# Full attention: ScalarE alone copies out the projected queries and keys, and a turn's side jobs are placed at other chunks

## The diff under test

ScalarE copies out both banks of every projection. The maxima, and the last row's and the joins' small work, stay with VectorE. The side jobs of a turn are now at chunks 10, 22, 34, 46 (values), 2, 6, 14, 18, 26, 30 (projections), and 38 and 50 (diagonal); in the final turn, which projects nothing, the values are at 2, 6, 10, 14. The last row of a batch is handled in the first turn of the next batch (the final one's in the final turn, shifted by 12 chunks), for which LS and VL have two buffers.

```diff
+        side_full = {**{10 + 12 * j: j for j in range(NVW)}, **{n: NVW + i for i, n in enumerate((2, 6, 14, 18, 26, 30))},
+                     **{38 + 12 * j: DL + j for j in range(NDL)}}
+        side_end = {**{2 + 4 * j: j for j in range(NVW)}, **{38 + 12 * j: DL + j for j in range(NDL)}}
+        side_at = lambda turn: side_full if turn < NTURN - 1 else side_end
...
-        VW_AT = {2 + 3 * j: j for j in range(NVW)}
-        PROJ_AT = {18 + 4 * j: NVW + j for j in range(NPR)}
-        DL_AT = {42 + 4 * j: DL + j for j in range(NDL)}
-        SIDE_AT = {**VW_AT, **PROJ_AT, **DL_AT}
         TURN_AT = {53 + 5 * j: j for j in range(len(G))}
-        LAST_AT = {16 + 8 * j: j for j in range(4)}
-        LAST_OUT_AT = {14: 0, 18: 1, 26: 2, 30: 3, 34: 4, 42: 5}
-        LAST_EXP_AT = 28
+        LAST_AT = {8: 0, 16: 1, 24: 2, 32: 3}
+        LAST_OUT_AT = {4: 0, 10: 1, 18: 2, 20: 3, 26: 4, 34: 5}
+        LAST_EXP_AT = 19
+
+        def of_last(turn, n):
+
+            if turn == NTURN - 1:
+                return B - 1, n - 12
+            return (turn // HP - 1, n) if turn % HP == 0 and turn > 0 else (0, -1)
...
+                    rest = slice(M3 * c + MH, M3 * c + M3)
+                    if i % 2 == 0:
+                        nc.scalar.activation(q[:, par, rest], pP[:, 512:512 + M3 - MH], ACT.Identity, scale=float(D) ** -0.5,
+                                             bias=bq[:, hp, c:c + 1]).then_inc(S["half_out"], 1)
+                    else:
+                        nc.scalar.activation(k[:, par, rest], pP[:, 512:512 + M3 - MH], ACT.Identity, bias=bT[:, hp, c:c + 1]).then_inc(S["half_out"], 1)
...
-                def piece_half(turn, i, pP):
-                    hp, par, c = turn % HP, turn % 2, i // 2
-                    cols = slice(M3 * c + MH, M3 * c + M3)
-                    if i % 2 == 0:
-                        nc.vector.tensor_scalar(q[:, par, cols], pP[:, 512:512 + M3 - MH], float(D) ** -0.5, bq[:, hp, c:c + 1],
-                                                ALU.mult, ALU.add).then_inc(S["half_out"], 1)
-                    else:
-                        nc.vector.tensor_scalar(k[:, par, cols], pP[:, 512:512 + M3 - MH], bT[:, hp, c:c + 1], None, ALU.add).then_inc(S["half_out"], 1)
```

More of the change, by code:

```diff
@@ L594, in stage_attn @@
         kl = r.sb("kl", [128, 2])
-        LS = r.sb("LS", [128, HP, 2, NT + 1])
+        LS = r.sb("LS", [128, 2, HP, 2, NT + 1])
         LE = r.sb("LE", [128, NG, NT + 1])
-        VL = r.sb("VL", [1, HP, 2, 64])
+        VL = r.sb("VL", [1, 2, HP, 2, 64])
         VP = r.sb("VP", [1, NG, 64])
@@ L642, in stage_attn @@
         NSIDE = NVW + NPR + NDL
+        side_full = {**{10 + 12 * j: j for j in range(NVW)}, **{n: NVW + i for i, n in enumerate((2, 6, 14, 18, 26, 30))},
+                     **{38 + 12 * j: DL + j for j in range(NDL)}}
+        side_end = {**{2 + 4 * j: j for j in range(NVW)}, **{38 + 12 * j: DL + j for j in range(NDL)}}
+        side_at = lambda turn: side_full if turn < NTURN - 1 else side_end
         def own(turn, j):
-            return NPR + NSIDE * turn + (j if turn < NTURN - 1 or j < NVW else j - NPR) + 1
-        VW_AT = {2 + 3 * j: j for j in range(NVW)}
-        PROJ_AT = {18 + 4 * j: NVW + j for j in range(NPR)}
-        DL_AT = {42 + 4 * j: DL + j for j in range(NDL)}
-        SIDE_AT = {**VW_AT, **PROJ_AT, **DL_AT}
-        TURN_AT = {53 + 5 * j: j for j in range(len(G))}
-        LAST_AT = {16 + 8 * j: j for j in range(4)}
-        LAST_OUT_AT = {14: 0, 18: 1, 26: 2, 30: 3, 34: 4, 42: 5}
-        LAST_EXP_AT = 28
+            table = side_at(turn)
+            return NPR + NSIDE * turn + [table[n] for n in sorted(table)].index(j) + 1
+        TURN_AT = {53 + 5 * j: j for j in range(len(G))}
+        LAST_AT = {8: 0, 16: 1, 24: 2, 32: 3}
[5 more added lines that the diff above has]
+            return (turn // HP - 1, n) if turn % HP == 0 and turn > 0 else (0, -1)
         JOIN_AT, WEIGHTS_AT, AT_AT = 4, 7, 10
@@ L662, in stage_attn @@
                 jobs.append(("score", turn, n))
-                if n in SIDE_AT and (turn < NTURN - 1 or SIDE_AT[n] not in PROJ_AT.values()):
-                    jobs.append(("side", turn, SIDE_AT[n]))
+                if n in side_at(turn):
+                    jobs.append(("side", turn, side_at(turn)[n]))
                 if n in TURN_AT and turn % HP == 0 and turn > 0:
                     jobs.append(("turn", turn // HP - 1, TURN_AT[n]))
-                if n in LAST_AT and turn % HP == HP - 1:
-                    jobs.append(("last", turn // HP, LAST_AT[n]))
+                of, when = of_last(turn, n)
+                if when in LAST_AT:
+                    jobs.append(("last", of, LAST_AT[when]))
         jobs += [("turn", B - 1, j) for j in range(len(G))]
@@ L746, in _ @@
             def _(pool):
-                nc.gpsimd.memset(LS[:, :, :, NT], -1e30).then_inc(S["zeroed_pool"], 1)
+                nc.gpsimd.memset(LS[:, :, :, :, NT].rearrange("p a c h -> p (a c) h"), -1e30).then_inc(S["zeroed_pool"], 1)
                 pool.wait_ge(S["zeroed_dve"], 6)
@@ L923, in _ @@
                                          mhi[64:128, par, CK * ck + 512:CK * ck + 1024], start=True, stop=True).then_inc(S["scores_ready"], 1)
-                        if n in SIDE_AT and (turn < NTURN - 1 or SIDE_AT[n] not in PROJ_AT.values()):
-                            side(turn, SIDE_AT[n])
+                        if n in side_at(turn):
+                            side(turn, side_at(turn)[n])
                         if n in TURN_AT and hp == 0 and b > 0:
                             turn_columns(b - 1, TURN_AT[n])
-                        if n in LAST_AT and hp == HP - 1:
-                            last_row(b, LAST_AT[n])
+                        of, when = of_last(turn, n)
+                        if when in LAST_AT:
+                            last_row(of, LAST_AT[when])
                 for j in range(len(G)):
@@ L1000, in _ @@
                                              accum_out=SS[0:TT, turn % 2, g, ck:ck + 1]).then_inc(S["exp_done"], 1)
-                        if n in SIDE_AT and (turn < NTURN - 1 or SIDE_AT[n] not in PROJ_AT.values()):
-                            side(turn, SIDE_AT[n])
+                        if n in side_at(turn):
+                            side(turn, side_at(turn)[n])
                         if n == WEIGHTS_AT and turn > 0:
                             weights(turn - 1)
-                        if n == LAST_EXP_AT and turn % HP == HP - 1:
-                            act.wait_ge(S["last_less"], turn // HP + 1)
+                        of, when = of_last(turn, n)
+                        if when == LAST_EXP_AT:
+                            act.wait_ge(S["last_less"], of + 1)
                             nc.scalar.activation(LE[:, :, :], LE[:, :, :], ACT.Exp).then_inc(S["last_exped"], 1)
@@ L1079, in last_scores @@
                     dve.wait_ge(S["side_done"], own(turn, j))
-                    ins = nc.vector.tensor_copy(LS[:, hp, :, 4 * j:4 * j + 4], pP[:, 512:520].rearrange("p (t h) -> p h t", h=2))
+                    ins = nc.vector.tensor_copy(LS[:, turn // HP % 2, hp, :, 4 * j:4 * j + 4], pP[:, 512:520].rearrange("p (t h) -> p h t", h=2))
                     if j == NVW - 1:
-                        nc.vector.tensor_copy(LS[0:1, hp, :, NT], pP[0:1, 520:522])
-                        ins = nc.vector.tensor_copy(VL[:, hp, :, :].rearrange("p h o -> p (h o)"), pP[0:1, 640:768])
+                        nc.vector.tensor_copy(LS[0:1, turn // HP % 2, hp, :, NT], pP[0:1, 520:522])
+                        ins = nc.vector.tensor_copy(VL[:, turn // HP % 2, hp, :, :].rearrange("p h o -> p (h o)"), pP[0:1, 640:768])
                     ins.then_inc(S["last_out"], 1)
@@ L1090, in made @@
                         dve.wait_ge(S["last_made"], 7 * b + n)
-                    scores = LS[:, :, :, :].rearrange("p a h t -> p (a h) t")
+                    scores = LS[:, b % 2, :, :, :].rearrange("p a h t -> p (a h) t")
                     if part == 0:
@@ L1114, in last_row @@
                         wide = la[:, :].rearrange("p (g a) -> p g a", a=1).to_broadcast((1, NG, 64))
-                        made(6, nc.vector.tensor_tensor(VP[:, :, :], VL[:, :, :, :].rearrange("p a h o -> p (a h) o"), wide, ALU.mult))
+                        made(6, nc.vector.tensor_tensor(VP[:, :, :], VL[:, b % 2, :, :, :].rearrange("p a h o -> p (a h) o"), wide, ALU.mult))
                         made(7, nc.vector.tensor_reduce(accl[:, :], VP[:, :, :].rearrange("p g o -> p o g"), AX.X, ALU.add))
@@ L1132, in _ @@
                                                 negate=True).then_inc(S["max_ready"], 1)
[L1133 to L1142, removed]
+                        j = side_at(turn)[n] if n in side_at(turn) else NSIDE
+                        if j < NVW:
+                            last_scores(turn, j)
+                        of, when = of_last(turn, n)
+                        if when in LAST_OUT_AT:
```

(1 more changed line is left out.)

## The program it belongs to

```python
qkv = x @ Wqkv + bqkv
q, k, v = jnp.reshape(qkv, (3, b, n, d, h))
score = jnp.einsum('bnqh,btqh->bnth', q, k) * d ** (-0.5)
attn = jax.nn.softmax(score, axis=1)
av = jnp.einsum('bnnh,bnqh->bnqh', attn, v)      # only the diagonal of attn is used
out = av.reshape(b, n, d * h) @ W0 + b0
```

## The kernel as it stood

| what | value |
|---|---|
| median time (3 runs) | 3755.28 us (3754.47 to 3757.45) |
| the profiled execution | 3758.54 us, span 3756.8 us |
| first and last score chunk's stretch | about 283 to 1600 us |
| VectorE maxima, x1024 | 1183.2 us busy, 1219 ns each |
| ScalarE exponentials, x1024 | 1114.0 us busy, 1088 ns each, and 193 ns to read the sum |
| ScalarE idle ahead of exponentials, waiting for a maximum | 110.0 us, 146 times |
| VectorE idle ahead of maxima, waiting for scores | 82.2 us, 110 times |
| busy in a turn's length without last row or output (366 to 450 us, 84 us) | PE 82.07, DVE 79.46, ACT 80.17 |
| ScalarE idle in such a turn, around the four value jobs | 0.50, 0.49, 0.38, 0.68, 1.00 |
| the same, after the first diagonal job | 0.76 |
| ScalarE idle in a turn with the last row, chunks 13 to 43 | 0.26, 0.23, 1.00, 0.18, 1.02, 0.16, 0.16, 2.16, 0.18, 1.28 |
| ScalarE between two copies of the six projected before turn 0 | 1.72, waiting for TensorE |

### One profiled run, no edit

One profiled execution on the slowest core, in us unless ns is written; L12 is line 12 of the kernel. 1 busy time (PEld: TensorE's weight loads), 2 busy tenths in 40 slices (PEclk: granted clock), 3 DMA queues, 4 the chain that ended last, 5 costly groups with the idle time before them and its releaser, 6 DMA issues. The chain is left out here.

```text
span 3756.8 us, 52174 instructions
## 1 busy us (share of the span) xinstructions
PE 2999.4 (80%) x18466; PEld 1440.6 (38%) x18467; DVE 2563.4 (68%) x4537; ACT 2123.2 (57%) x4316; POOL 681.2 (18%) x677
## 2 busy tenths in 40 slices
PE   4549999999999999965888888849996887671585
PEld 4324433433343344322333333323233764461453
DVE  3629999899999999966877778424442443393596
ACT  2129999899989889954565566613332230220342
POOL 0320111111111111212000000123441000105553
PEclk9979999999999999986899999969998898875898
DMA  2051111111211111112000000153324132370112
GB/s 51 1 129 24 23 23 32 34 23 29 49 34 23 23 34 23 23 31 82 9 7 14 11 10 7 38 116 73 74 63 113 41 67 53 90 167 18 35 31 62
DMA packets 125273, 168.25 MB, mean 45 GB/s; under 512 B 87993, under 2 KB 99642, under 8 KB 117074
## 3 DMA queue, kind: packets, MB, share of 16 engines
q1 hardware_dynamic: 110400, 153.63, 18.2%
q0 software_dynamic: 5248, 5.71, 0.6%
q10 hardware_dynamic: 9393, 5.88, 0.5%
HBM read 86.94 MB, written 40.19 MB: 34 GB/s over the span
## 5 line engine op out<-in xcount | busy, mean ns | idle before, releaser
L1131 DVE TENSOR_REDUCE att_NM<-att_ring 128x1 f32<-128x1024 f32 x1024 | 1183.2, 1219 | 101.9 <-PE att_ring L922 98.9
L999 ACT ACTIVATE att_ring<-att_ring,att_NM 128x1024 f32<-128x1024 f32 x1024 | 1114.0, 1088 | 115.3 <-DVE att_NM L1131 113.9
L920 PE MATMUL att_ring<-att_q,att_k 64*128 64x512 f32 x2048 | 1057.4, 626 | 66.7 <-ACT att_ring L999 35.5
L922 PE MATMUL att_ring<-att_q,att_k 64*128 64x512 f32 x2048 | 1057.5, 627 | 0.0
L920 PEld LDWEIGHTS att_ring<-att_q,att_k 64*128 64x128 f32 x2048 | 332.2, 187 | 686.1 <-ACT att_ring L999 479.5
L1677 DVE TENSOR_REDUCE gqa_NM<-gqa_ring 128x1 f32<-128x512 f32 (+3 forms) x640 | 350.7, 604 | 109.2 <-PE gqa_ring L1475 58.6
L1614 ACT ACTIVATE gqa_PT<-gqa_ring 128x512 f32<-128x512 f32 (+3 forms) x640 | 313.5, 542 | 158.9 <-PE gqa_ring L1498 94.2
L922 PEld LDWEIGHTS att_ring<-att_q,att_k 64*128 64x128 f32 x2048 | 332.0, 187 | 0.0
L2048 DVE TENSOR_TENSOR moe_hh<-moe_sg,moe_p 128x484 f32<-128x484 f32 x204 | 134.4, 659 | 200.1 <-ACT moe_sg L1985 200.1
L1475 PE MATMUL gqa_ring<-gqa_KS,gqa_QS 128*128 128x512 bf16 (+3 forms) x640 | 221.4, 377 | 50.9 <-ACT gqa_PT L1614 17.5
L1498 PE MATMUL gqa_ring<-gqa_QS,gqa_KS 128*128 128x512 bf16 (+3 forms) x640 | 223.2, 362 | 29.2 <-ACT gqa_PT L1614 20.4
(11 more groups left out here) (521 smaller groups left out, 4542.3 us busy)
## 6 DMA issues: line engine op xcount, KB each, us to landing
moe_xw<-route_weights SPq DMA_DIRECT2D x17, 968.0 KB, 7.2
att_k<-att_k SPq DMA_DIRECT2D x32, 512.2 KB, 7.1
att_q<-att_q SPq DMA_DIRECT2D x32, 512.2 KB, 7.8
n_T<-h SPq DMA_DIRECT2D x40, 192.0 KB, 4.2
by_freq<-stu_Yf SPq DMA_DIRECT2D x16, 320.0 KB
stu_YT<-by_freq SPq DMA_DIRECT2D x16, 320.0 KB, 5.4
moe_fs<-x_moe SPq DMA_DIRECT2D x4, 1028.5 KB, 10.5
sel_X<-in_x SPq DMA_DIRECT2D x4, 1024.0 KB
```

The costliest lines, as they stand in the source:

```text
L920: nc.tensor.matmul(to[0:TT, 0:512], lo[0:64, par, TT * t:TT * t + TT], mlo[0:64, par, CK * ck:CK * ck + 512], start=True, stop=True)
L922: nc.tensor.matmul(to[0:TT, 512:1024], hi[64:128, par, TT * t:TT * t + TT], mhi[64:128, par, CK * ck + 512:CK * ck + 1024], start=True, st ...
L999: nc.scalar.activation(to[0:TT, :], to[0:TT, :], ACT.Exp, bias=NM[0:TT, turn % 2, g, ck:ck + 1], accum_out=SS[0:TT, turn % 2, g, ck:ck + 1 ...
L1131: nc.vector.tensor_reduce(NM[0:TT, turn % 2, g, ck:ck + 1], slot("score", turn, n)[0:TT, :], AX.X, ALU.max, negate=True).then_inc(S["max_r ...
```

## Measured

Run time went up by 0.64%.

The changed kernel takes 3779.8 us (median of 4, 3774.2 to 3781.7), the kernel before 3756.1 us in the runs beside it: ratio 1.0064, 95% interval 1.0051 to 1.0076, slower by 24 us. The profiled execution spans 3777.6 us against 3756.8.

The account below looks back on a forecast made before the run. The prediction took ScalarE to set the pace in the attention stage, nearly level with VectorE. Adding 47 us and giving back 13 and 9 made 25 us more, from 3755 to about 3779 us, range 3763 to 3792.

Parts of the forecast that it names:

- the added cost: On ScalarE: 44 us for second copies in 90 projections plus 3 us before the first turn, 47 us added.
- the 22 us that it expected back: ScalarE idle time to be removed: 13 us at the value jobs over 16 turns, 9 us at the last row.
- ScalarE sets the pace, and the second copy adds 0.49 us a projection, 44 us in all.: Attention stage: ScalarE paces wherever neither engine waits; VectorE's hidden half becomes ScalarE work, about 0.49 us for 90 projections.
- 3 us before the first turn.: Six projections before the first turn, standing in line with TensorE: the second copy on ScalarE adds 3 us.
- Spreading the value jobs gives back 0.8 us in each of 16 turns, 13 us.: Four value jobs a turn: of 3.05 us idle, 1.05 above four times 0.50 is removable, some 0.25 stays.
- a freer VectorE doesn't shorten these waits: Value and diagonal jobs: waits of 0.50 and 0.76 us follow from the ring, so VectorE's slack leaves them.
- The last row costs ScalarE half as much behind doubled copies, 9 us.: Last row of a batch: costs ScalarE nearly 6 us; half goes in three batches, 9 us back.
- The output columns' waits stay.: Output columns: ScalarE's waits there remain, with nothing given back.
- The strongest rival: VectorE's 2.9 us slack a turn removes value, diagonal and last-row waits, near 3720 us; faster by over 0.2%: chance 0.12.

## Afterwards

### Why the forecast total held and its terms did not

The main cause of the 24 us is that ScalarE now copies the second half of every projection. With that alone, jobs and last row in their old places, the kernel takes 3781.6 us, 25 us more than before. With the new places alone it takes 3766.5 us, 10 us more. Both together, the change, take 3779.8: once the copies are doubled, the new places neither help nor hurt.

The forecast was 3779 us, but two groups of its terms missed by about the same amount in opposite directions: the added cost was 23 us too high, and of the 22 us that it expected back next to nothing came. That the total came within 1 us is luck.

- *ScalarE sets the pace, and the second copy adds 0.49 us a projection, 44 us in all.* The direction was right, the pace-setter wrong. Both engines showed starts 1.13 us apart and no gap, but only VectorE was at its limit: in the kernel before, 1001 of 1024 exponentials start within 0.06 us of the end of their maximum, and in the changed kernel ScalarE starts exponentials every 1.09 us wherever VectorE is ahead. TensorE's scores were ready 0.88 us before such a maximum, so it wasn't the limit either. The price of a copy was read from such a row too: 0.51 us from copy to exponential was the wait for a maximum. A half costs ScalarE 0.43 us, and each projection 0.81 to 0.83 us instead of 0.48; 15 faster chunks a turn give 0.6 us back. Net 1.4 us a turn, 21 us in 15 turns. The term was twice too large. The Trainium skill, page "Perfetto Trace Analysis", section "Identifying the Most-Contended Engine", takes the highest occupancy as the sign of the bottleneck for these two engines. Here the busy times in the 84 us that hold a plain turn (80.17 us ScalarE, 79.46 VectorE) point to ScalarE, and the pace was VectorE's; the measurement decides. The page "VectorE: DVE Perf Modes", section "The TRN2 errata", again of the Trainium skill, has 172 cycles plus one a column at 1.2 GHz for ScalarE reading PSUM, by which 341 columns would be an estimated 0.43 us; the trace agrees with 0.43.
- *3 us before the first turn.* Measured 2.45: the six projections there start 2.27 us apart before and 2.67 after.
- *Spreading the value jobs gives back 0.8 us in each of 16 turns, 13 us.* It gave nothing in the plain turns; only the last turn got shorter, by 1.8 us. The forecast took 0.50 us, the wait of the first value job, for the price of each, and called the rest removable. But the four are not alike: TensorE needs 1.88, 2.10, 2.10 and 2.24 us for them, and apart they leave 0.45, 0.89, 0.89 and 0.86 us of ScalarE idle, 3.1 us; close together, with the join and the token weights among them, they left 3.05. That a freer VectorE doesn't shorten these waits held only in part: at the same new places, with VectorE sharing the copies, the four leave 0.69, 1.03, 1.03 and 0.86 us, 3.6 in all, against 3.1 without, and the join's 0.48 us goes too. The Trainium skill, "Perfetto Trace Analysis", section "Optimization Strategy" says of the same gap repeating on the engine that should be busy that there may be too little PSUM for the next tile; the trace agrees in so far as the gap stands at every value job behind a ring of four slots. A deeper ring wasn't tried.
- *The last row costs ScalarE half as much behind doubled copies, 9 us.* It didn't. In its new chunks, moved to a turn of its own, it costs 6.7 us above a plain turn where no clock dip falls in, and it cost 6.6 before; with the doubled copies and its old place 6.0. Together with the output columns it cost 14.9 us a batch above plain turns and now costs 15.7, 2.5 us more in three batches, most of it in the wait at the first output job. Its cost is less VectorE's work than the ring slot that a tiny job holds until VectorE comes to it, and the new chunks 10 and 34 put that behind value jobs: 2.10 and 1.88 us of idle. With those parts moved four chunks away, and the output jobs by one, the kernel took 3771.0 us, 7 to 9 us less (16.9 us above the kernel before beside it, where the change costs 23.7). The three first turns shrank by 9.3 us; the moves account for about 5.7 of it and TensorE's clock for the rest (last section).
- *The output columns' waits stay.* Nearly; the first went from 0.98 to 1.74 us, and the second is 1.48 us where no clock dip falls in, against 1.47 before.

So the forecast of 25 us (47 - 13 - 9) stands against about 23.5 (copies and start) - 2 (ordinary turns) - 2 (the last turn, 84.04 to 82.25 us) + 2.5 (last row and output) = 22, where the traces show 20.6 us in the stage. The strongest rival, a time near 3720 us by VectorE's slack removing the waits, is refuted by ScalarE's waits for maxima: 106.7 us before and 100.9 after, from the first exponential to the last, where it needed 83 of them gone.

### What to carry to other kernels

When two engines hand a buffer to each other at the same start-to-start pace, the profile's idle column doesn't tell which of them sets it. Compare the end of the one's instruction with the start of the other's: 0.03 us apart, here, the second followed the first; 0.5 us apart, it went at a pace of its own. And take the pace of each where the other is known to be ahead; a difference of 4% in pace hid here inside "busy", and it halves the price of work moved to the faster one. And before side jobs in a ring are moved, price each by the time that its slot is held and by what stands in the next four places: one job may cost twice as much as another of its kind (0.89 and 0.45 us here), and a tiny one that waits for another engine can cost more than a long one.

### What the runs showed of the hardware

ScalarE's recorded durations grew when it ran at its own pace: exponentials of one shape take 1.09 us each while held back, and 1.09, 1.10, 1.11, 1.11, then 1.14 to 1.16 behind a second doubled copy, with starts still 1.09 us apart. The start-to-start time is the cost here, not the duration.

TensorE's granted clock dips in the turn with the output columns. The columns of these rows are the stretch, its length, the busy time of PE, PEld, DVE, ACT and POOL with instruction counts, the granted clock as a share of 2.4 GHz, the DMA share and GB/s. In the kernel before, in the first turn of the last batch but one (turn 8):

```profile
1042.00:1048.00 6.00, 6.00 (x36) 3.22 (x34) 4.44 (x5) 3.56 (x7) 0.00 (x0) 1.00 0.00 0
1048.00:1054.00 6.00, 3.56 (x10) 1.39 (x10) 5.12 (x6) 3.52 (x6) 0.00 (x0) 0.75 0.40 85
```

In the same turn of the changed kernel:

```profile
1046.00:1052.00 6.00, 4.75 (x30) 2.79 (x28) 4.28 (x5) 4.26 (x9) 1.11 (x2) 1.00 0.01 3
1052.00:1058.00 6.00, 4.80 (x20) 2.91 (x21) 4.71 (x6) 3.94 (x7) 0.00 (x0) 0.72 0.00 0
1058.00:1064.00 6.00, 3.54 (x21) 1.60 (x19) 4.19 (x6) 2.69 (x6) 0.00 (x0) 1.00 0.00 0
1064.00:1070.00 6.00, 6.00 (x20) 2.59 (x22) 4.93 (x5) 3.83 (x7) 0.00 (x0) 0.72 0.76 175
```

And with the jobs moved apart:

```profile
1052.00:1058.00 6.00, 3.89 (x23) 1.94 (x20) 4.55 (x6) 4.34 (x8) 0.00 (x0) 1.00 0.00 0
1058.00:1064.00 6.00, 5.67 (x20) 2.44 (x20) 4.93 (x5) 3.49 (x6) 0.00 (x0) 0.72 0.76 175
```

The changed kernel has two dips in this turn where the others have one. A mean of 0.72 is a stretch in part at 2.4 and in part at 1.2 GHz. One batch earlier (turn 4) it is the other way round. The kernel before has two dips there:

```profile
694.00:700.00 6.00, 4.32 (x15) 1.93 (x16) 4.80 (x6) 3.57 (x7) 0.00 (x0) 0.72 0.00 0
...
706.00:712.00 6.00, 5.58 (x18) 2.48 (x20) 4.64 (x5) 3.08 (x5) 0.00 (x0) 0.72 0.75 175
```

and the changed kernel none:

```profile
702.00:708.00 6.00, 3.57 (x23) 2.34 (x24) 5.85 (x7) 4.25 (x9) 0.00 (x0) 1.00 0.00 0
708.00:714.00 6.00, 3.54 (x17) 1.44 (x17) 4.59 (x6) 3.53 (x7) 0.00 (x0) 1.00 0.00 0
714.00:720.00 6.00, 5.71 (x26) 2.06 (x24) 5.89 (x6) 5.23 (x9) 0.00 (x0) 1.00 0.76 175
```

Over the three such turns the dips are 2, 1, 1 before, 0, 2, 2 in the changed kernel, and 0, 1, 1 with the jobs moved apart. Each time TensorE had stood idle 2.44 to 2.46 us for the output columns shortly before, but it stands so twice in every one of these turns, with a dip or without. What decides it was not isolated.

What a dip costs can be read from turns of one kernel that otherwise do the same. The changed kernel's take 97.6 us without a dip and 100.4 and 100.3 with two; the kernel before 90.3 and 90.1 with one and 91.9 with two; with the jobs moved apart 95.7 with none, 96.7 and 96.6 with one. So a dip costs some 1 us, and two together up to 2.8. The second output job's wait is 1.48 us in the changed kernel's turn without a dip, and 2.72 and 2.75 in the two others: its fall to 1.47 us owes nothing to the moved jobs. Where neither kernel has a dip, moving the jobs won 1.9 us; three times that, 5.7 us, is my estimate of their worth in the three turns, and the other 3.6 of the 9.3 us are the clock's. Four dips in the turns of the kernel before stand against four in the changed one, so they hardly touch the 20.6 us of the change.
